# A language-model tower with attention and a routed spline layer on one core: three pieces of work of the first two batches are moved to another place or another queue

## The chip, the cores and the metric

The kernel runs on one core of one Trainium2 chip. The metric is the device time of one execution in microseconds (us). Within the core TensorE (PE in the rows, PEld for its weight loads), VectorE (DVE), ScalarE (ACT) and GpSimd (POOL) work beside each other, and SyncE (SP) issues DMAs.

## The reference, cut to what matters

```python
# x: 16 x 512 token numbers.  Per batch of 512 positions:
h = softpos(concat over two steps(embedding * sqrt(128) + position code, causal conv of width 3))   # 512 x 512
z = layernorm(h)
q, k, v = z @ Wq.T + bq, z @ Wk.T + bk, z @ Wv.T + bv          # 16 heads of 32
h = h + softmax(q @ k.T / sqrt(32)) @ v @ Wout.T + bout
h = h + routed_spline(layernorm(h))     # per token: best of 64 tiles by signs, 8 columns, min and max over all tokens
```

The float32 products with `Wq`, `Wk` and `Wv` are made of three products of rounded parts (`fp32r`): weight hi by value hi, weight lo by value hi, weight hi by value lo. `hi` is the rounded value, and `lo` is what the rounding left.

## The kernel before

A batch is one sequence of 512 positions, and there are 16. All engines run one order of work that is written out by hand: `PLAN` gives 16 slots (steps of attention: 4 head groups by 4 key tiles), and in each slot the score tiles `S`, the stream of score maxima and sums `M` (shown as `x`), and the units of the dense layers `U`. `SLOT_STEPS` adds to it where each unit's evacuation (`E`) comes. The loop over `b` runs from -2 to 16. In `b = -2` only the front of batch 0 is computed (embedding, convolution, the two selection softmaxes). In `b = -1` its layer norm, the transposed rows `ZT0` to `ZT3`, the units `Q0`, `K0`, `Q1`, `K1` and so on run, beside the front of batch 1. So `b = -2` and `b = -1` are a filling stage in which little lies beside a chain of steps, and from `b = 0` on all is overlapped. After the last batch comes a closing stage, the spline layer's tables and sums.

The parts of the filling stage that matter here:

- **Weights.** `weight_parts(k)` (L812, ScalarE) writes the rounded weights `wq_hi`, `wk_hi`, `wv_hi`; `weight_rest(k)` (L996, VectorE) writes `wq_lo`, `wk_lo`, `wv_lo`. `WEIGHT_SLOT = [8, 11, 13]` puts ScalarE's three at slots 8, 11 and 13 of `b = -2`. VectorE does the first two at the same slots, and the third at the end of `prepare()` at slot 0 of `b = -1`. TensorE first reads the value weights in unit `V0`, slot 13 of `b = -1`.
- **Front of batch 0.** TensorE's `SEL1T` transposes the second selection, ScalarE copies it out (`sel_t`, L845), TensorE's `EXT1` multiplies it by the position matrix (L680), ScalarE writes the last quarter of the rows (`h_rest`, L852), VectorE takes statistics (L1059, L1062), GpSimd makes the reciprocal deviation (`ln1`, L1359 to L1362), and VectorE normalises (L1070).
- **Second batch's embedding.** GpSimd gathers its rows after `ln1` (L1335, four indirect DMAs). VectorE's `embed(1)` (L1002) scales them and adds the position code at the end of slot 5, between the lower parts of `ZT1` and `ZT2` (`z_t_lo`, L1032). TensorE's unit `EX` (L638 on `emb`) needs it and comes before `Q0` (L644).
- **Query and key rows to their stacks.** For each head group ScalarE writes the rounded rows `qk_hi` (L866) and VectorE the rest `qk_lo` (L1036). `to_stack` on SyncE sends the four heads' rounded rows (L536, 4 DMAs of 64 KB), the four heads' rests (L539, 4 DMAs), and then a copy of the rounded rows within the stack (L541, 256 KB), after waiting for all rounded rows. ScalarE may not write the next group's `qk_hi` before the stack before it has landed. SyncE's order is `Q0`, `K0`, a spill of the convolution's rows (`out_h`, L525), `Q1`, `K1`, and so on. `k` is the number of the unit: 0 for `Q0`, 1 for `K0`.

Of the kernel before, what the change touches and what calls it, by code (L numbers as in the profile page):

```python
# [39 lines left out]
H, DH = 16, 32  # L40
# [70 lines left out]
SEL_EXP_TILES = [{} for _ in range(SLOTS)]  # L111
SEL_EXP_TILES[7] = {2: (0, 0), 4: (0, 1), 5: (0, 2), 6: (0, 3)}
SEL_EXP_TILES[10] = {2: (1, 0), 3: (1, 1), 4: (1, 2), 5: (1, 3)}
WEIGHT_SLOT = [8, 11, 13]


def order_of_slots():
# [72 lines left out]
def preparing(b, t, slot):  # L190

    return b == -1 and t == slot


def present(n):
    return 0 <= n < B
# [9 lines left out]
def build(nc, io):  # L206
    with ExitStack() as ctx:
# [6 lines left out]
        def sem(name):  # L214
            return ctx.enter_context(nc.semaphore(name))
# [153 lines left out]
        qk_hi_ready = sem("qk_hi_ready")  # L369
        qk_lo_ready = sem("qk_lo_ready")  # L370
        stack_hi = sem("stack_hi")
        q_stack_in = sem("q_stack_in")
        k_stack_in = sem("k_stack_in")
        max_mm = sem("max_mm")
# [116 lines left out]
        def _(sp):  # L491
# [35 lines left out]
            def to_stack(n, g, which):  # L527
                k = n * 8 + 2 * g + which
                stack_in = (q_stack_in, k_stack_in)[which]

                stack = (k_stack if which else q_stack)[:, :, :, :].bitcast(F32)
                hi, lo = (qk_part[p][:, which, :].bitcast(F32) for p in (0, 1))
                again, low = (DH, 2 * DH) if which else (2 * DH, DH)
                sp.wait_ge(qk_hi_ready, k + 1)
                for i in range(HG):
                    sp.dma_start(stack[0:DH, g, i, :], hi[DH * i:DH * (i + 1), :]).then_inc(stack_hi, 16)  # L536
                sp.wait_ge(qk_lo_ready, k + 1)
                for i in range(HG):
                    sp.dma_start(stack[low:low + DH, g, i, :], lo[DH * i:DH * (i + 1), :]).then_inc(stack_in, 16)  # L539
                sp.wait_ge(stack_hi, 64 * (k + 1))  # L540
                sp.dma_start(stack[again:again + DH, g, :, :], stack[0:DH, g, :, :]).then_inc(stack_in, 16)  # L541

            def shift_rows(n, g):
# [262 lines left out]
        def _(act):  # L806
# [26 lines left out]
            def unit(b, name, n):  # L833
                bank = unit_bank(name)
                j = int(name[-1]) if name[-1].isdigit() else 0
                if name == "EX":
                    act.wait_ge(front_mm, 7 * n + 1)
                    wait(act, z_mm, KT * n)
                    a(h_emb[:, 2:2 + T].rearrange("c (p t) -> c t p", t=KT),
                      bank.rearrange("c (t p) -> c t p", t=KT), ACT.Copy).then_inc(h_emb_ready, 1)  # L840
                elif name in ("SEL0T", "SEL1T"):
                    j = int(name[3])
                    act.wait_ge(front_mm, 7 * n + (6 if j else 3))
                    wait(act, front_mm, 7 * n + (5 if j else 0))
                    a(sel_t[:, :], bank, ACT.Copy).then_inc(sel_t_ready, 1)  # L845
                elif name[:3] == "EXT":
                    act.wait_ge(front_mm, 7 * n + (7 if j else 5))
                    wait(act, z_mm, KT * n)
                    out = h_rest[:, 2 * j, :]
                    if j == 0:  # L850
                        out, bank = out.rearrange("c (p t) -> c t p", t=KT), bank.rearrange("c (t p) -> c t p", t=KT)
                    a(out, bank, ACT.Copy).then_inc(ext_ready, 1)  # L852
                elif name == "CONV":
                    act.wait_ge(front_mm, 7 * n + 2)
                    wait(act, z_mm, KT * n)
                    a(h_rest[:, 1, :], bank, ACT.Identity, bias=conv_b[:, 0:1]).then_inc(conv_ready, 1)
                elif name[:2] == "ZT":
                    act.wait_ge(z_mm, KT * n + j + 1)
                    wait(act, k_mm, G * n)
                    wait(act, v_mm, KT * n)  # L860
                    a(z_t[0][:, j, :], bank, ACT.Copy).then_inc(z_hi, 1)
                elif name[0] in "QK":
                    which = "QK".index(name[0])
                    act.wait_ge((q_mm, k_mm)[which], G * n + j + 1)
                    wait(act, (q_stack_in, k_stack_in)[which], 80 * (G * n + j))
                    a(qk_part[0][:, which, :], bank, ACT.Identity, bias=bqk[:, which, j:j + 1]).then_inc(qk_hi_ready, 1)  # L866
                elif name[0] == "V":
                    act.wait_ge(v_mm, KT * n + j + 1)
                    wait(act, attn_mm, 16 * (n - 1) + 12 + j + 1)
                    a(v[:, j, :], bank, ACT.Copy).then_inc(v_ready, 1)  # L870
# [32 lines left out]
            def batch(b):  # L903
                late = None
                for t in range(SLOTS):
# [2 lines left out]
                        prepare()  # L908
                    if b == -2 and t in WEIGHT_SLOT:
                        weight_parts(WEIGHT_SLOT.index(t))  # L910
                    exps = SEL_EXP_TILES[t] if present(b + 2) else {}
                    seen = 0
                    for step in SLOT_STEPS[t]:
# [47 lines left out]
        def _(dve):  # L961
# [8 lines left out]
            def prepare():  # L970

                dve.wait_ge(const_in, 16 * CONST_LOADS)
                vec.tensor_scalar(bqk[:, 0, :], bqk[:, 0, :], SCORE_SCALE, None, ALU.mult)
                vec.reduce_sum(mean_slope[:, :], table[:, 128:256].rearrange("t (j g) -> t j g", g=GRID), X_AXIS).then_inc(setup_vec, 1)
                dve.wait_ge(setup_vec, 3)
                vec.tensor_scalar(tile_sign[:, :], mean_slope[:, :], 0.0, None, ALU.is_lt).then_inc(setup_vec, 1)
                dve.wait_ge(setup_vec, 4)
                vec.scalar_tensor_tensor(tile_sign[:, :], mean_slope[:, :], 0.0, tile_sign[:, :],
                                         ALU.is_gt, ALU.subtract).then_inc(setup_vec, 1)
                for c in range(KT):  # L980
                    last = vec.tensor_scalar(bias_rows[:, c, :], ones[:, :], bv[:, c:c + 1], None, ALU.mult)
                last.then_inc(setup_vec, 1)
                weight_rest(2)

            def biases():

# [182 lines left out]
            def batch(b):  # L1169
                for t in range(SLOTS):  # L1170
# [6 lines left out]
                    for step in SLOT_STEPS[t]:  # L1177
# [20 lines left out]
                        if step == ("S", 3):  # L1198
                            if t in Z_SLOT and present(b + 1):
                                z_tiles(b + 1, Z_SLOT.index(t))  # L1200
                            if t in NORM_SLOT and present(b - 1):
                                normalize(b - 1, NORM_SLOT.index(t))
                        elif step[0] == "E" and present(b + step[2]):
                            unit(b, step[1], b + step[2])
                        elif step[0] == "S" or step[0] == "U":
                            next(between, None)
                    for _ in between:
# [6 lines left out]
                        prepare()  # L1214
                    if preparing(b, t, SLOTS - 1):
                        biases()
                    if b == -2 and t in WEIGHT_SLOT[0:2]:
                        weight_rest(WEIGHT_SLOT.index(t))
                    if t == EMBED_SLOT and present(b + 2):
                        embed(b + 2)  # L1220

            dve.wait_ge(front_in, 16 * FRONT_LOADS)
# [250 lines left out]
```

## Time and profile before

| | us |
|---|---|
| runs of the kernel before | 2049.4, 2049.28, 2044.5 (median 2049.28) |
| the profiled execution, its own time | 2050.5 |
| its span, first to last instruction | 2048.7 |
| TensorE busy in the span | 1864.3 (91%) |
| VectorE, ScalarE busy | 1595.0 (78%), 1595.7 (78%) |
| mean granted TensorE clock | 0.949 |

The profile is one execution. A row of a timeline gives the start, the duration, the engine, the line of the kernel, the operation, what it writes and reads, and in brackets how long the engine had been idle and what released it. A granted clock of 1.0 is 2.4 GHz and 0.5 is 1.2 GHz.

### The profile page before, as it was taken

What the parts mean: (1) busy time and instruction counts of PE and PEld (TensorE: products, weight loads), DVE (VectorE), ACT (ScalarE), POOL (GpSimd) and SP (SyncE); (2) the same over time, 40 slices, a digit from 0 to 9 for tenths busy, and PEclk for the clock granted to TensorE, in tenths of its full rate; (3) what the DMA queues carried; (4) which work ended last, traced back from release to release, by engine and by line L of the source; (5) the groups of instructions that cost most, each with busy time, mean ns of one, the idle gap of its engine ahead of it and who ended that gap; (6) DMA issues with size and microseconds to landing.
All of it is one profiled execution on the core that took longest, in us unless ns stands there. A gap on an engine that the chain in (4) does not pass through costs nothing.

```text
span 2048.7 us, 29378 instructions
## 1 busy us (share of the span) xinstructions
PE 1864.3 (91%) x8044; PEld 1117.4 (55%) x8044; DVE 1595.0 (78%) x3450; ACT 1595.7 (78%) x4084; POOL 726.8 (35%) x1164
## 2 busy tenths in 40 slices
PE   3899999999999999999999999999999999996394
PEld 2556555555555555555555655555555555542283
DVE  5465797978788887979797878879797977775687
ACT  3588897979898888879797978888797978882245
POOL 2010424343333334243524233342425233234357
PEclk7999999999999999999999999999999999988555
DMA  4425252525344342515152433425251524321234
GB/s 150 109 66 127 58 130 55 137 60 130 84 105 108 82 124 66 141 48 136 53 133 76 115 99 89 120 69 140 50 136 47 134 67 101 86 58 42 93 74 95
DMA packets 123700, 194.15 MB, mean 95 GB/s; under 512 B 40208, under 2 KB 44176, under 8 KB 119440
## 3 DMA queue, kind: packets, MB, share of 16 engines
q1 hardware_dynamic: 115728, 187.90, 35.1%
q0 software_dynamic: 7808, 4.36, 1.6%
q8 instruction: 66, 1.08, 0.2%
q14 instruction: 98, 0.80, 0.1%
HBM read 49.89 MB, written 40.53 MB: 44 GB/s over the span
## 4 chain that ended last, share of the span: by engine, by line
PE 59%; DVE 14%; ACT 10%; issue 6%; POOL 4%; SPq 4%; DMA 3%; POOLq 0%; ACTq 0%; DVEq 0%
PE ps_u L644 17%; PE ps_u L695 11%; PE ps_v L747 9%; PE ps_t L734 9%; PE ps_m L718 8%; ACT ps_m L891 4%; ACT prob L930 3%; DVE minus_max L1186 3%; DMA q_stack<-shift_t 2%; POOL out_h L1434 2%; PE ps_u L676 2%; DVE qk_lo L1036 1%; DVE z_t_lo L1032 1%; SPq L608 1%; ACT qk_hi L866 1%
## 5 line engine op out<-in xcount | busy, mean ns | idle before, releaser
L1186 DVE TENSOR_REDUCE minus_max<-ps_m 128x1 f32<-128x512 f32 x1024 | 678.7, 684 | 225.3 <-PE ps_m L718 222.8
L891 ACT ACTIVATE ps_m<-ps_m,minus_max 128x512 f32<-128x512 f32 x1024 | 685.0, 671 | 121.1 <-DVE minus_max L1186 120.8
L930 ACT ACTIVATE prob<-ps_t 128x512 f32<-128x512 f32 x1024 | 588.2, 596 | 142.8 <-PE ps_t L734 139.4
L734 PE MATMUL ps_t<-q_stack,k_stack 98*128 98x512 f32 x1024 | 458.6, 475 | 16.7 <-DMA q_stack<-shift_t 11.6
L718 PE MATMUL ps_m<-k_stack,q_stack 96*128 96x512 f32 x1024 | 419.1, 448 | 11.4 <-ACT ps_m L891 9.7
L734 PEld LDWEIGHTS ps_t<-q_stack,k_stack 98*128 98x128 f32 x1024 | 186.8, 190 | 257.8 <-issue 172.0
L747 PE MATMUL ps_v<-prob,v 128*32 128x512 f32 x2048 | 305.4, 614 | 0.8 <-DVE attn_t L1090 0.5
L718 PEld LDWEIGHTS ps_m<-k_stack,q_stack 96*128 96x128 f32 x1024 | 192.7, 191 | 137.2 <-ACT ps_m L891 66.7
L695 PE MATMUL ps_u<-wo,attn_t 128*128 128x512 f32 x512 | 257.8, 599 | 3.7 <-DVE attn_t L1090 3.7
L1397 POOL TENSOR_TENSOR sign<-sign,slope_sign 128x512 bf16<-128x512 bf16 x64 | 74.1, 1158 | 417.5 <-ACT sign L901 417.4
L891 ACT ACTIVATION_READ_ACCUMULATOR ps_m<-ps_m,minus_max 128x1 f32 x1024 | 218.6, 214 | 0.0
L1403 POOL TENSOR_TENSOR xf<-xf,onehot 128x512 f32<-128x512 f32 x64 | 69.0, 1078 | 286.8 <-DVE tile_idx L1136 286.8
L1036 DVE SCALAR_TENSOR_TENSOR qk_lo<-ps_u,bqk,qk_hi 128x512 fp32r<-128x512 f32 x128 | 95.7, 747 | 70.5 <-ACT qk_hi L866 70.5
L1420 POOL TENSOR_TENSOR back_h<-back_h,bout 128x512 f32<-128x512 f32 x64 | 80.2, 1285 | 196.7 <-DMA back_h<-out_h 196.7
L695 PEld LDWEIGHTS ps_u<-wo,attn_t 128*128 128x128 f32 x512 | 96.6, 191 | 64.9 <-issue 45.8
L747 PEld LDWEIGHTS ps_v<-prob,v 128*32 128x32 f32 x2048 | 50.7, 109 | 133.9 <-issue 90.1
L644 PE MATMUL ps_u<-z_t_hi,wk_hi 128*128 128x512 f32 x256 | 103.7, 405 | 19.8 <-DVE qk_lo L1036 19.8
L866 ACT ACTIVATE qk_hi<-ps_u,bqk 128x512 fp32r<-128x512 f32 x128 | 88.5, 691 | 23.3 <-PE ps_u L644 18.0
L644 PE MATMUL ps_u<-z_t_hi,wq_hi 128*128 128x512 f32 x256 | 103.1, 403 | 1.0 <-DVE z_t_lo L1032 1.0
L644 PE MATMUL ps_u<-wv_hi,z_t_hi 128*128 128x512 f32 x256 | 102.8, 401 | 0.0
L644 PE MATMUL ps_u<-z_t_hi,wq_lo 128*128 128x512 f32 x256 | 101.7, 397 | 0.0
L644 PE MATMUL ps_u<-z_t_lo,wq_hi 128*128 128x512 f32 x256 | 101.2, 395 | 0.0
(186 smaller groups left out, 3142.6 us busy)
## 6 DMA issues: line engine op xcount, KB each, us to landing
out_h<-back_h SPq DMA_DIRECT2D x88, 256.0 KB, 2.8
q_stack<-qk_hi SPq DMA_DIRECT2D x256, 64.0 KB, 2.0
q_stack<-qk_lo SPq DMA_DIRECT2D x256, 64.0 KB, 2.0
q_stack<-q_stack SPq DMA_DIRECT2D x64, 256.0 KB, 3.0
k_stack<-qk_hi SPq DMA_DIRECT2D x256, 64.0 KB, 2.0
k_stack<-qk_lo SPq DMA_DIRECT2D x256, 64.0 KB, 2.0
k_stack<-k_stack SPq DMA_DIRECT2D x64, 256.0 KB, 3.4
recip<-recip_rows SPq DMA_DIRECT2D x256, 64.0 KB, 2.4
```

The lines of the kernel that those rows point to most:

```text
L644: last = mm(out, lhs(a), rhs(w), start=(c == 0 and a == w), stop=(c == KT - 1 and w == 1))
L695: last = mm(bank, attn_t[:, part, j * P:(j + 1) * P], wo[:, part, :], start=(part == 0), stop=(part == KT - 1))
L718: mm(bank, q_stack[0:SCORE_ROWS, sg, i, qt * P:(qt + 1) * P], k_stack[0:SCORE_ROWS, sg, i, :], start=True, stop=True).then_inc(max_mm, 1)
L734: mm(ps_t[:, i % 2, :], k_stack[0:SHIFT_ROWS, g, i, kt * P:(kt + 1) * P], q_stack[0:SHIFT_ROWS, g, i, :], start=True, stop=True).then_inc( ...
L747: last = mm(ps_v[DH * i:DH * (i + 1), :], v[:, kt, DH * hh:DH * (hh + 1)], prob[:, i, :], start=(kt == 0), stop=(kt == KT - 1))
L866: a(qk_part[0][:, which, :], bank, ACT.Identity, bias=bqk[:, which, j:j + 1]).then_inc(qk_hi_ready, 1)
L891: a(bank, bank, ACT.Exp, bias=minus_max[:, g % 2, s:s + 1], accum_out=exp_sum[:, g % 2, s:s + 1]).then_inc(exp_sum_ready, 1)
L930: a(prob[:, i, :], ps_t[:, i % 2, :], ACT.Exp).then_inc(prob_ready, 1)
L1036: vec.scalar_tensor_tensor(qk_part[1][:, which, :], bank, bqk[:, which, j:j + 1], qk_part[0][:, which, :].bitcast(F32), ALU.add, ALU.subtr ...
L1186: vec.tensor_reduce(minus_max[:, mg % 2, k:k + 1], stream_bank(step), X_AXIS, ALU.max, negate=True).then_inc(max_ready, 1)
L1397: gp.tensor_tensor(s, s, slope_sign[:, :], ALU.mult).then_inc(signed_ready, 1)
L1420: gp.tensor_tensor(back_h[:, r, :], back_h[:, r, :], bout[:, :], ALU.add).then_inc(bout_added, 1)
```

## The change

Three pieces of the filling stage are placed elsewhere. Nothing is computed that was not before, and nothing is left out.

1. ScalarE's `wv_hi` goes from slot 13 of `b = -2` to slot 3 of `b = -1`, and VectorE's `wv_lo` from `prepare()` to behind unit `EX` of `b = -1`.
2. In `b = -1`, `embed(1)` stands behind the lower part of `ZT3` instead of behind that of `ZT1`.
3. The rounded rows of `K0` of batch 0 are sent by ScalarE, straight behind its own `qk_hi`, on a semaphore of their own (`first_hi`). SyncE sends the rests and the copy.

```diff
-WEIGHT_SLOT = [8, 11, 13]
+WEIGHT_SLOT = [8, 11]
+VALUE_SLOT = 3
...
+        first_hi = sem("first_hi")
...
-                sp.wait_ge(qk_hi_ready, k + 1)
-                for i in range(HG):
-                    sp.dma_start(stack[0:DH, g, i, :], hi[DH * i:DH * (i + 1), :]).then_inc(stack_hi, 16)
+                if k != 1:
+                    sp.wait_ge(qk_hi_ready, k + 1)
+                    for i in range(HG):
+                        sp.dma_start(stack[0:DH, g, i, :], hi[DH * i:DH * (i + 1), :]).then_inc(stack_hi, 16)
...
-                sp.wait_ge(stack_hi, 64 * (k + 1))
+                if k == 1:
+                    sp.wait_ge(first_hi, 64)
+                else:
+                    sp.wait_ge(stack_hi, 64 * (k + (k == 0)))
...
+                    if name == "K0" and n == 0:
+                        act.wait_ge(qk_hi_ready, 2)
+                        for i in range(HG):
+                            nc.scalar.dma_start(k_stack[0:DH, 0, i, :].bitcast(F32), qk_part[0][DH * i:DH * (i + 1), 1, :].bitcast(F32)).then_inc(first_hi, 16)
...
+                    if preparing(b, t, VALUE_SLOT):
+                        weight_parts(2)
...
-                weight_rest(2)
...
+                            if b == -1 and step[1] == "ZT3":
+                                embed(b + 2)
+                            if b == -1 and step[1] == "EX":
+                                weight_rest(2)
...
-                    if b == -2 and t in WEIGHT_SLOT[0:2]:
+                    if b == -2 and t in WEIGHT_SLOT:
                         weight_rest(WEIGHT_SLOT.index(t))
-                    if t == EMBED_SLOT and present(b + 2):
+                    if t == EMBED_SLOT and present(b + 2) and b != -1:
                         embed(b + 2)
```

How the instructions stand (line numbers of the kernel that is listed; the changed kernel's are up to some 20 higher). ScalarE, from the end of the first batch's front to the first units of the second step, before:

```order
L852 ACTIVATE h_rest<-ps_u 128x4x128 [waits front_mm]
L812 ACTIVATE wv_hi<-attn_t 128x2048 [waits wv_in]
L845 ACTIVATE sel_t<-ps_u 128x512 [waits front_mm]
L852 ACTIVATE h_rest<-ps_u 128x512 [waits front_mm]
L861 ACTIVATE z_t_hi<-ps_u 128x512 [waits z_mm,const_in]
```

And ScalarE in the changed kernel, the same place and on to the first key unit:

```order
L858 ACTIVATE h_rest<-ps_u 128x4x128 [waits front_mm]
L851 ACTIVATE sel_t<-ps_u 128x512 [waits front_mm]
L858 ACTIVATE h_rest<-ps_u 128x512 [waits front_mm]
L818 ACTIVATE wv_hi<-attn_t 128x2048 [waits wv_in,const_in]
L867 ACTIVATE z_t_hi<-ps_u 128x512 [waits z_mm] x4
...
L872 ACTIVATE qk_hi<-ps_u,bqk 128x512 [waits k_mm]
L876 DMA k_stack<-qk_hi 32x512 [waits qk_hi_ready]
L876 DMA k_stack<-qk_hi 32x512 x3
L862 ACTIVATE h_rest<-ps_u,conv_b 128x512 [waits z_mm,front_mm]
```

`wv_hi` has gone from ahead of `sel_t` to behind the last `h_rest` of batch 0, and the four DMAs of `K0` stand between its `qk_hi` and the evacuation of batch 1's convolution.

VectorE in `b = -1`, from the bias rows to `Q0`, before and then in the changed kernel:

```order
L981 TENSOR_SCALAR xf<-ones,bv 128x128 x4
L996 SCALAR_TENSOR_TENSOR wv_lo<-attn_t,wv_hi 128x2048 [waits weight_hi]
...
L1032 TENSOR_TENSOR z_t_lo<-ps_u,z_t_hi 128x512 [waits z_hi] x2
L1002 SCALAR_TENSOR_TENSOR emb<-emb,posenc 128x512 [waits rows_in]
L1032 TENSOR_TENSOR z_t_lo<-ps_u,z_t_hi 128x512 [waits z_hi] x2
L1011 TENSOR_REDUCE sel_stat<-emb 128x4 [waits emb_ready]
```

```order
L1043 TENSOR_TENSOR z_t_lo<-ps_u,z_t_hi 128x512 [waits z_hi] x4
L1013 SCALAR_TENSOR_TENSOR emb<-emb,posenc 128x512 [waits rows_in]
L1022 TENSOR_REDUCE sel_stat<-emb 128x4 [waits emb_ready]
L1023 TENSOR_SCALAR sel_stat<-sel_stat 128x4 [waits front_vec]
L1007 SCALAR_TENSOR_TENSOR wv_lo<-attn_t,wv_hi 128x2048 [waits weight_hi]
L1047 SCALAR_TENSOR_TENSOR qk_lo<-ps_u,bqk,qk_hi 128x512 [waits qk_hi_ready]
```

The embedding has moved behind all four `z_t_lo`, and `wv_lo` to just ahead of the rest of `Q0`. The orders of TensorE and of GpSimd are the same in both kernels.

## Rows read from the trace of the kernel before

**Rows 1.** The page: TensorE's busy time; its granted clock in 40 slices.
```profile
PE 1864.3 (91%) x8044; PEld 1117.4 (55%) x8044; DVE 1595.0 (78%) x3450; ACT 1595.7 (78%) x4084; POOL 726.8 (35%) x1164
...
PEclk7999999999999999999999999999999999988555
```

**Rows 2.** Timeline, 24 to 35 us, all engines: start, duration, engine, line, operation.
```profile
27.08 1.95 ACT L812 ACTIVATE wv_hi<-attn_t 128x2048 fp32r<-128x2048 f32 x1
...
28.89 0.61 ACT L845 ACTIVATE sel_t<-ps_u 128x512 f32<-128x512 f32 x1
29.18 1.27 DVE L1054 BATCH_NORM_STATS2 stats<-h_rest 128x6 f32<-128x512 f32 x2
...
31.73 0.60 ACT L852 ACTIVATE h_rest<-ps_u 128x512 f32<-128x512 f32 x1 [2.23 <-PE ps_u L680]
...
33.56 0.25 POOL L1359 TENSOR_SCALAR scr<-mv 128x4 f32<-128x4 f32 x1 [25.94 <-DVE mv L1062]
...
34.81 2.27 DVE L996 SCALAR_TENSOR_TENSOR wv_lo<-attn_t,wv_hi 128x2048 fp32r<-128x2048 f32 x1
```

**Rows 3.** Chain of waits, the gather's piece: start, duration, what.
```profile
43.06 2.56 DMA emb<-in_emb_table,token_ids
```

**Rows 4.** Timeline, 45 to 48 us: transposed rows, embedding, unit EX.
```profile
45.26 0.60 ACT L861 ACTIVATE z_t_hi<-ps_u 128x512 fp32r<-128x512 f32 x1 [0.26 <-PE ps_u L638]
45.64 0.69 DVE L1002 SCALAR_TENSOR_TENSOR emb<-emb,posenc 128x512 f32<-128x512 f32 x1 [1.71 <-DMA emb<-in_emb_table,token_ids]
46.25 1.28 DVE L1032 TENSOR_TENSOR z_t_lo<-ps_u,z_t_hi 128x512 fp32r<-128x512 f32 x2
...
47.08 1.09 PE L638 MATMUL ps_u<-ident,emb 128*128 128x128 f32 x4 [1.85 <-DVE z_t_lo L1032]
```

**Rows 5.** Timeline of SyncE's queue, 49 to 70 us.
```profile
49.32 0.33 SPq L525 DMA_DIRECT2D out_h<-h_emb  x1
53.84 2.49 SPq L536 DMA_DIRECT2D q_stack<-qk_hi  x4
56.38 4.04 SPq L539 DMA_DIRECT2D q_stack<-qk_lo  x4
...
61.10 2.49 SPq L536 DMA_DIRECT2D k_stack<-qk_hi  x4
...
66.80 0.58 SPq L525 DMA_DIRECT2D out_h<-h_rest  x1
67.42 2.69 SPq L536 DMA_DIRECT2D q_stack<-qk_hi  x4
```

**Rows 6.** Timeline, 55 to 82 us, ScalarE and TensorE beside that queue.
```profile
55.88 0.69 ACT L866 ACTIVATE qk_hi<-ps_u,bqk 128x512 fp32r<-128x512 f32 x1 [0.52 <-PE ps_u L644]
...
58.45 0.69 ACT L856 ACTIVATE h_rest<-ps_u,conv_b 128x512 f32<-128x512 f32 x1 [1.89 <-PE ps_u L676]
...
65.71 0.60 PE L638 MATMUL ps_u<-ident,sel 128*128 128x128 f32 x4
65.91 0.69 ACT L866 ACTIVATE qk_hi<-ps_u,bqk 128x512 fp32r<-128x512 f32 x1 [6.77 <-PE ps_u L644]
...
75.77 0.69 ACT L866 ACTIVATE qk_hi<-ps_u,bqk 128x512 fp32r<-128x512 f32 x1 [1.83 <-DMA q_stack<-q_stack]
...
81.54 0.69 ACT L866 ACTIVATE qk_hi<-ps_u,bqk 128x512 fp32r<-128x512 f32 x1 [2.19 <-DMA k_stack<-k_stack]
```

**Rows 7.** Windows: span, PE, PEld, DVE, ACT, POOL busy; granted clock, DMA share, GB/s.
```profile
30.00:32.00 2.00, 1.70 (x2) 0.12 (x1) 0.45 (x1) 0.27 (x1) 0.00 (x0) 0.50 0.00 0
...
52.00:54.00 2.00, 2.00 (x9) 1.58 (x8) 0.15 (x1) 0.87 (x2) 0.00 (x0) 0.82 0.00 0
```

**Rows 8.** Timeline of TensorE: two matmuls of Q0, and two of K0.
```profile
51.81 0.63 PE L644 MATMUL ps_u<-z_t_hi,wq_hi 128*128 128x512 f32 x1
52.23 0.62 PE L644 MATMUL ps_u<-z_t_hi,wq_lo 128*128 128x512 f32 x1
...
53.16 0.39 PE L644 MATMUL ps_u<-z_t_hi,wk_lo 128*128 128x512 f32 x1
53.39 0.39 PE L644 MATMUL ps_u<-z_t_lo,wk_hi 128*128 128x512 f32 x1
```

## The prediction, made before the changed kernel was run

> **What bounds the kernel now.** The page is read first: TensorE is busy for 91% of the span [rows 1]. Of the 40 slices of the granted clock, of some 51 us each, only the first and those near the end are below nine tenths. So the kernel has a long stage paced by TensorE, a filling stage and a closing stage, and the change touches the first 82 us alone. Per batch nothing is removed, so whatever it gains comes once, and behind the filling stage the rest of the program is moved as a whole: no later step waits for a fixed hour. That is why I read the timeline and not shares of busy time.
>
> The timeline shows two chains in that stage. The first runs from ScalarE's `sel_t` through `EXT1`, the last quarter of the rows and GpSimd's steps to the gather and the normalised rows [rows 2, 3]. TensorE does two matmuls in 30 to 32 us and has half its clock. The second begins with `Q0`: SyncE's queue sends 8 DMAs and a copy per unit, at 0.63 us each, nearly without a gap [rows 5], and ScalarE waits for its landings twice, 1.83 us before the `qk_hi` at 75.77 and 2.19 us before that at 81.54 [rows 6].
>
> **The change, part by part.**
>
> *Value weights.* ScalarE does `wv_hi` from 27.08 for 1.95 us, and only then `sel_t`, at 28.89 [rows 2]. Without it `sel_t` can start at 27.08: 28.89 - 27.08 = **1.81 us** earlier. It is on the chain, for `h_rest` at 31.73 has waited 2.23 us for TensorE, which waited for `sel_t`, and GpSimd's first step at 33.56 has waited 25.94 us. What could be late next: VectorE's statistics of the other quarters end at 29.18 + 1.27 = 30.45, and the last quarter would now be ready at 31.73 + 0.60 - 1.81 = 30.52, so all of it passes, by 0.07 us. The constants that `prepare` waits for are in: the DMA engines move nothing from 30 to 32 us [rows 7]. `wv_hi` in its new place (1.95 us from 30.5) ends near 32.5; ScalarE's next work comes near 40. Its price is nothing, and without that idle stretch it would be 1.95 us. `wv_lo` (2.27 us, [rows 2]) leaves 34.81, where VectorE had until 38.6 to wait for GpSimd, so this gives nothing, and comes behind unit `EX`, near 48.4 to 50.7, ahead of the rest of `Q0`, which VectorE can't do before TensorE and ScalarE are at about 53.8 [rows 5]. Nothing too.
>
> *Embedding.* I work in the old kernel's hours. The gather's rows land at 45.62 [rows 3], and VectorE embeds at 45.64, then does two `z_t_lo` from 46.25 to 47.53; TensorE starts `EX` at 47.08 [rows 4]. Now VectorE is not held by the gather: the last `z_t_lo` can start when its `z_t_hi` is there, 45.26 + 0.60 = 45.86, the embedding follows 0.61 later (the spacing of 45.64 and 46.25), at 46.5, and ends at 47.2. `EX`, which stands ahead of `Q0` on TensorE, begins at about 47.26. That is **0.18 us later**. The gather moves by the same 1.81 us, as it stands behind GpSimd's steps, so it is not late. If it came 0.9 us late, it would hold only `EX`, as before.
>
> *K0's rounded rows.* SyncE loses 4 issues, 2.49 + 0.04 = 2.53 us [rows 5]. After the copy of `Q0` the rests of `K0` go at 61.10 instead of 63.63, the spill at 64.27 instead of 66.80, and SyncE is free at 64.9. But the next rows to send are those of `Q1`, and ScalarE has them at 65.91 + 0.69 = 66.60, behind TensorE [rows 6]. They went at 67.42. So 67.42 - 66.62 = **0.80 us** of the 2.53 is left, plus up to 0.2 where the issues of 67.42 took 2.69 us and may now take 2.49. This goes on: the landing for which ScalarE waits at 75.77, and the one at 81.54, come that much earlier, and the waits of 1.83 and 2.19 us are longer than it. I take 0.85. On ScalarE, its own `qk_hi` ends at 56.57; four issues priced as SyncE's end at 59.1, so the convolution's `h_rest` goes from 58.45 to 59.1 [rows 6]. Its first reader on TensorE's path is the transposing at 65.71, so 6 us cover it. Its spill has SyncE's turn at 64.27: covered. The issue price on ScalarE's queue is not in this trace, since no DMA is issued there. The nearest rows are SyncE's: 0.33 us for a DMA alone (49.32), and 4.04 - 3 x 0.63 = 2.15 us for the longest in the stretch, the last of the four at 56.38. I take 0.63 with the gap, the price of the same transfer. At 2.15 ScalarE is free at 65.2 and `h_rest` ends at 65.9, 0.2 us late, so the bounds of this are 0 and 0.2 us.
>
> The Trainium skill says, in DMA: Bandwidth & Descriptors, "Issuing engines are not separate DMA queues", that issuing from several engines saves only the sequencer's time. That is what is counted here. The same page, in "Queues, rings and completion order", says that SP and ACT have no descriptor generator of their own; by this the issues of ScalarE from 56.6 and of SyncE from 56.4 would hold each other up, and the 0.85 would be 0. The trace has rows on either side. A DMA behind others takes 0.58 (the spill at 66.80), one alone 0.33 (49.32), so something behind the queue fills up. Yet the first `qk_hi` issue of 53.84, after a pause of 4 us, has the same 0.6 as the rest.
>
> *TensorE's clock.* It is at half (1.2 GHz) from 26 us on, and rises in the window 52 to 54 (0.82 [rows 7]); matmuls start 0.42 us apart before and 0.23 after [rows 8], and TensorE had worked without a pause since 47.08. If the rise comes 1.63 us earlier with the work, it costs nothing. If it stays at its old hour, 52.66, the first 1.5 us of `K0` run at half and lose 0.75. Then `Q1` is as much later, and that eats the 0.80 above. If it came right at the start of `Q0`, its 12 matmuls would gain 12 x (0.42 - 0.23) = 2.3. I take no change.
>
> The sum: -1.81 + 0.18 - 0.85 = **-2.5 us**, against the profiled execution 2050.5 - 2.5 = 2048.0. That execution lies 1.2 above the median of the three runs, so I forecast 2049.28 - 2.5 = **2046.8**. A measurement of this kernel can tell about 0.3%, or 6.1 us, from no change: the three runs are 4.9 us apart. So the forecast is: faster in the trace, the same in the time.
>
> **The rivals.**
>
> *Two issuing engines hold each other up, or the clock rises at its old hour.* Either leaves the second chain where it was. For it: the spill's 0.58 against 0.33. Against: the first issue at 53.84. Gain 1.81 - 0.18 = 1.6, time 2047.7. Chance 0.27.
>
> *The clock rises early or the closing stage runs better.* Gain 2.5 + 2.3 = 4.8, time 2044.5; with the spread of the runs such a time can pass the 6.1 us. Against it is that TensorE is as thinly used before 47 us as it was. Chance 0.13.
>
> *The parts cancel.* If VectorE's statistics are late by a gap that I don't see, or the gather doesn't follow (its token numbers come on SyncE's queue behind VectorE's `prepare`), the 1.81 is lost at `EX`; with the 0.18 and no gain on the queue the time is 2049.5. Chance 0.06.
>
> *ScalarE is held by its new queue, and the kernel is slower.* The place is between `K0` and the convolution's `h_rest`. TensorE's transposing at 65.71 needs that copy, so the four issues have 65.71 - 0.69 - 56.6 = 8.4 us, or 2.1 each. From there each further us of an issue costs 4, and above 2.7 each it is slower than before. With 4 us each, near twice the longest seen, 16 - 8.4 = 7.6 late: -1.6 + 7.6 = +6, time 2055.3. For it: a queue that is used for the first time. Against: no issue in these rows is over 2.15, and it would have to be all four. Chance 0.04.
>
> **How the numbers follow.** The forecast has 0.50, and its own spread with it. The terms alone give 2044.5 to 2049.5; the runs of one kernel lay 4.8 below and 0.1 above their median, and a new median may be off by 2 to 3 us either way. The range is therefore 2042.0 to 2051.0; it leaves out the slower rival and the outer part of that spread. Faster by over 0.3% (below 2043.1) takes the early clock and a low draw, 0.12; slower by over 0.3% takes the last rival, 0.03; within 0.3% 0.85.
>
> **What would show it.** Right: `sel_t` at about 27.1, GpSimd's first step at 31.8, `EX` at 45.4 and not at 47.1, four issues on ScalarE's queue of about 0.6 each from 55 us on, `Q1`'s rows sent at 65.0 (67.42 less 2.4), and the `qk_hi` of 81.54 at about 79.0. The stack rows of any later batch should stand 2 to 3 us earlier. Wrong: issues on SyncE's queue that stretch above 1 us while ScalarE issues; `Q1` still sent right behind the spill; the last quarter's statistics waiting; or a filling stage that is 2.5 us shorter and a total that moves by more than 6, which would then come from the clock in the long or the closing stage.

## The result and the profile after

The changed kernel has a median of 2044.3 us where the kernel before has 2049.3 us beside it (20 runs of each), a ratio of 0.9976 with a 95% interval of 0.9967 to 0.9986. That is 2.9 to 6.8 us less: the interval leaves out "no change", the gain stays within the 0.3% of the forecast, and it is twice the 2.5 us that were forecast. The profiled execution took 2048.6 us.

The page first, with TensorE's busy time, its granted clock in 40 slices, and the queue that ScalarE now has:
```profile
PE 1865.0 (91%) x8044; PEld 1116.0 (55%) x8044; DVE 1596.8 (78%) x3450; ACT 1595.7 (78%) x4084; POOL 726.1 (35%) x1164
...
PEclk7999999999999999999999999999999999998655
...
q10 hardware_dynamic: 192, 0.26, 0.1%
```
Busy times are those of [rows 1] within 2 us, so what was gained is idle time, and the place to look for it is the first 80 us, where the edits lie. This is the timeline of the changed kernel, 26 to 36 us, the part that answers to [rows 2]:
```profile
26.64 1.10 ACT L858 ACTIVATE h_rest<-ps_u 128x512 f32<-128x512 f32 x1
...
27.50 0.67 ACT L851 ACTIVATE sel_t<-ps_u 128x512 f32<-128x512 f32 x1
...
30.40 0.60 ACT L858 ACTIVATE h_rest<-ps_u 128x512 f32<-128x512 f32 x1 [2.23 <-PE ps_u L686]
30.89 1.90 ACT L818 ACTIVATE wv_hi<-attn_t 128x2048 fp32r<-128x2048 f32 x1
...
32.23 0.25 POOL L1374 TENSOR_SCALAR scr<-mv 128x4 f32<-128x4 f32 x1 [24.65 <-DVE mv L1073]
...
32.56 1.04 POOL L1355 TENSOR_TENSOR rstd<-scr,expo 128x4 f32<-128x4 f32 x1
...
33.69 0.19 POOL L1356 TENSOR_TENSOR scr<-rstd 128x4 f32<-128x4 f32 x1
...
35.09 0.24 POOL L1377 TENSOR_SCALAR shift<-shift 128x4 f32<-128x4 f32 x1
```
The same steps of GpSimd in the kernel before, from its timeline (the prediction had read the first step, and not these):
```profile
33.89 1.04 POOL L1340 TENSOR_TENSOR rstd<-scr,expo 128x4 f32<-128x4 f32 x1
35.02 2.13 POOL L1341 TENSOR_TENSOR scr<-rstd 128x4 f32<-128x4 f32 x1
37.23 0.20 POOL L1342 TENSOR_TENSOR scr<-scr 128x4 f32<-128x4 f32 x1
```
One multiplication of 4 numbers in each partition, the second of the chain, took 2.13 us before and takes 0.19 now. In the kernel before it stands beside VectorE's `wv_lo`, 34.81 to 37.08 [rows 2], and ends 0.07 us behind it. Its neighbours take 0.2 us, so 1.94 us of it was waiting, inside an instruction that counts as busy.

The next stretch, 41 to 57 us, answers to [rows 4 to 6]:
```profile
42.56 0.69 DVE L1043 TENSOR_TENSOR z_t_lo<-ps_u,z_t_hi 128x512 fp32r<-128x512 f32 x1 [0.16 <-ACT z_t_hi L867]
43.17 0.68 DVE L1013 SCALAR_TENSOR_TENSOR emb<-emb,posenc 128x512 f32<-128x512 f32 x1
...
43.91 1.12 PE L644 MATMUL ps_u<-ident,emb 128*128 128x128 f32 x4 [2.01 <-DVE emb L1013]
...
48.91 0.69 ACT L872 ACTIVATE qk_hi<-ps_u,bqk 128x512 fp32r<-128x512 f32 x1 [2.72 <-PE ps_u L650]
...
52.35 3.66 ACTq L876 DMA_DIRECT2D k_stack<-qk_hi  x4
56.11 0.69 ACT L862 ACTIVATE h_rest<-ps_u,conv_b 128x512 f32<-128x512 f32 x1 [3.79 <-issue]
61.66 0.69 ACT L872 ACTIVATE qk_hi<-ps_u,bqk 128x512 fp32r<-128x512 f32 x1 [4.87 <-PE ps_u L650]
...
76.27 0.69 ACT L872 ACTIVATE qk_hi<-ps_u,bqk 128x512 fp32r<-128x512 f32 x1 [2.19 <-DMA k_stack<-k_stack]
```
And SyncE's queue beside it:
```profile
49.62 2.49 SPq L539 DMA_DIRECT2D q_stack<-qk_hi  x4
52.16 3.83 SPq L542 DMA_DIRECT2D q_stack<-qk_lo  x4
56.04 0.59 SPq L547 DMA_DIRECT2D q_stack<-q_stack  x1
56.67 2.53 SPq L542 DMA_DIRECT2D k_stack<-qk_lo  x4
```
`K0`'s rounded rows go from ScalarE while SyncE sends the rests of `Q0`; SyncE's copy of `Q0` is followed at once by the rests of `K0`. The `qk_hi` of 61.66 is that of `Q1`; SyncE is free before it, so its rows leave with it, at 62.37.

Executions start up to 1.2 us apart, so I set the hours (start times) of each against a mark that no edit here moves: the start of ScalarE's first `h_rest` (26.21 us before, 26.64 in the changed kernel). "Steps begin" and "last step" are GpSimd's (`scr<-mv`, the last `shift`), `K2` is the `qk_hi` that waits for `K0`'s copy (81.54 in [rows 6]), "batch 2" its embedding on VectorE. Worked out from the timelines of all runs:
```
us from h_rest    steps begin  last step     EX  qk_hi(Q0)  Q1 sent     K2  batch 2
before                   7.35      12.15  20.87      26.92    41.21  55.33   111.44
changed                  5.59       8.45  17.27      22.27    35.73  49.63   105.70
e11 changed again        5.33       8.19  17.05      23.02    36.52  50.34   107.62
e1 value weights         5.57       8.43  17.48      23.47    37.11  51.23   107.34
e2 wv_lo moved           7.35      10.21  18.95      24.12    38.38  52.45   110.94
e3 wv_hi moved           5.58      10.37  18.98      24.63    38.79  52.86   110.95
e4 wv_lo in four         7.35      12.36  21.04      26.92    40.42  54.42   110.50
e5 embedding alone       7.35      12.14  21.02      26.92    40.83  54.94   111.04
e6 SyncE sends K0        5.40       8.26  17.11      22.99    36.48  50.37   106.50
e7 4 matmuls             5.41       8.27  16.75      22.78    36.28  50.10   107.45
e8 4 + 1                 5.59       8.45  16.85      21.88    35.35  49.29   105.38
e9 4 + 1 + 2             5.41       8.27  16.30      19.75    33.20  47.04   103.12
e10 one input            5.59       9.58  18.21      24.20    38.49  52.61   108.67
```
By the first two rows, the changed kernel gains 1.76 us at GpSimd's first step, 3.70 at its last, 3.60 at `EX`, 4.65 at `qk_hi(Q0)`, 5.48 at `Q1`'s rows, 5.70 at `K2` and 5.74 at batch 2. The 1.94 between the first and the last step was not in my sum at all. It is not the only surprise: 1.05 between `EX` and `qk_hi(Q0)` wasn't there either.

### The profile page after: what moved, and what is told of

It is laid out like the page before. It is cut to its first block, busy times and chain, and to the rows that moved or that the text cites. A ratio compares the mean times of both kernels' runs of the same rounds, so it can differ in the third digit from the quotient of the medians.

```text
span 2046.8 us, 29378 instructions
## 1 busy us (share of the span) xinstructions
PE 1865.0 (91%) x8044; PEld 1116.0 (55%) x8044; DVE 1596.8 (78%) x3450; ACT 1595.7 (78%) x4084; POOL 726.1 (35%) x1164
## 3 DMA queue, kind: packets, MB, share of 16 engines
q8 instruction: 66, 1.08, 0.2%
## 4 chain that ended last, share of the span: by engine, by line
PE 59%; DVE 15%; ACT 10%; issue 6%; POOL 4%; DMA 3%; SPq 3%; POOLq 0%; ACTq 0%; DVEq 0%
PE ps_u L650 17%; PE ps_u L701 11%; PE ps_v L753 9%; PE ps_t L740 9%; PE ps_m L724 8%; ACT ps_m L901 4%; DVE minus_max L1197 4%; ACT prob L942 3%; DMA q_stack<-shift_t 2%; POOL out_h L1449 2%; PE ps_u L682 2%; DVE qk_lo L1047 1%; DVE z_t_lo L1043 1%; SPq L614 1%; ACT qk_hi L872 1%
## 5 line engine op out<-in xcount | busy, mean ns | idle before, releaser
L650 PE MATMUL ps_u<-wv_hi,z_t_lo 128*128 128x512 f32 x256 | 101.9, 398 | 0.0
L650 PE MATMUL ps_u<-wv_lo,z_t_hi 128*128 128x512 f32 x256 | 101.4, 396 | 0.0
```

The source lines that it names most:

```text
L650: last = mm(out, lhs(a), rhs(w), start=(c == 0 and a == w), stop=(c == KT - 1 and w == 1))
```

## The experiments

Two theories of the 1.94 us. **The block:** while VectorE's `wv_lo` runs, GpSimd gets no access to SBUF, so the step that it meets lasts as long. **The start:** the step was slow for another reason (a first use of its data, say), and the gain came from elsewhere. A third question is the clock, as the 1.05 us lie in `Q0`'s matmuls. The time of a single execution scatters by 5 us either way, so where a kernel ran once only, I read the hours of the table and not its time.

### The value weights, together and one by one

`e1_value_weights`, the kernel before with the value weights' part of the change alone:
```
-                    if b == -2 and t in WEIGHT_SLOT:
+                    if b == -2 and t in WEIGHT_SLOT[0:2]:
                         weight_parts(WEIGHT_SLOT.index(t))
+                    if preparing(b, t, 3):
+                        weight_parts(2)
...
-                weight_rest(2)
...
+                            if b == -1 and step[1] == "EX":
+                                weight_rest(2)
```


> Both halves of the value weights moved, nothing else. Times from the start of ScalarE's first h_rest (26.21 in the kernel before, 26.64 in the changed one). Port theory (VectorE's 128x2048 wv_lo holds GpSimd off while it runs): GpSimd's first step of ln1 at +5.5 instead of +7.35, its last at +8.4 instead of +12.15, none of its steps but the power over 0.3 us, unit EX at +17.2 (before +20.87). Theory of the prediction (only the 1.81 us of sel_t counts): GpSimd's last step at +10.3, EX at +19.1.

A single execution: 2042.6 us, beside 2053.2 of the kernel before. The last step comes 3.72 us earlier, `EX` 3.39, `K2` 4.10, batch 2 4.10. Up to `EX` that is nearly all of the changed kernel's gain (3.60); at `K2` it is 4.10 of 5.70, and most of the rest is the clock, for `Q0` takes 5.25 us here and 4.24 in the changed kernel.

`e2_lo_only` has only the last two pieces of that diff (`wv_lo` moved), `e3_hi_only` only the first (`wv_hi` moved).

> Only wv_lo moved behind EX; wv_hi stays ahead of sel_t. Port theory: GpSimd's first step stays at +7.35, its second multiply (L1341) takes 0.2 instead of 2.13 us, the last step is at +10.2, EX about 1.9 earlier, at +18.9. Theory of the prediction: VectorE had slack there, so the last step stays at +12.15 and EX at +20.87.

> Only wv_hi moved behind the last h_rest; wv_lo stays in prepare. Port theory: GpSimd's first step at +5.6, but one of its steps takes 2 us again while wv_lo runs, last step at +10.3, EX at +19.1. A rival that the long step was a chance event of one execution: no step over 0.3 us but the power, last step at +8.5, EX at +17.3.

GpSimd's timeline in `e2_lo_only`:
```profile
33.47 1.04 POOL L1341 TENSOR_TENSOR rstd<-scr,expo 128x4 f32<-128x4 f32 x1
34.60 0.19 POOL L1342 TENSOR_TENSOR scr<-rstd 128x4 f32<-128x4 f32 x1
```
And the timeline of `e3_hi_only`, where `wv_lo` stays in `prepare` and comes as much earlier as everything else:
```profile
33.47 2.27 DVE L998 SCALAR_TENSOR_TENSOR wv_lo<-attn_t,wv_hi 128x2048 fp32r<-128x2048 f32 x1
33.68 2.13 POOL L1343 TENSOR_TENSOR scr<-rstd 128x4 f32<-128x4 f32 x1
```
The slow step goes with `wv_lo` and comes back with it. Moving `wv_lo` alone brings the last step 12.15 - 10.21 = 1.94 us forward and `EX` 1.92; moving `wv_hi` alone brings them 1.78 and 1.89 forward. At the last step the two add up to the 3.72 of both. The block stands and the other theory falls. Their times, 2056.7 and 2047.0 us in a single execution each, say nothing: both kernels stand at the same hour at batch 2. (There they lead by 0.5 us only, where they led by 2.88 and 2.47 at `K2`: that stretch took 56.1 us in most executions and 58.5 and 58.1 in these two. The changed kernel has 56.1 and 57.3 in its two executions, so this is scatter and not an edit.)

### What holds GpSimd

`e4_lo_quarters` leaves `wv_lo` in its old place, in four instructions. If the block lasts only for an instruction, GpSimd gets a turn after the first piece.
```
-                weight_rest(2)
+                dve.wait_ge(weight_hi, 3)
+                for c in range(KT):
+                    last = vec.scalar_tensor_tensor(wv[1][:, c, :], attn_t[:, c, :], 1.0, wv[0][:, c, :].bitcast(F32),
+                                                    ALU.mult, ALU.subtract)
+                last.then_inc(weight_lo, 1)
```


> The kernel before, with wv_lo in prepare cut into four pieces of 512 columns. Port theory with a hold for one whole instruction: a step of GpSimd waits for one piece at most, 0.6 us, then gets its turn, so L1341 and its followers take up to 0.6 to 0.8 us each while the pieces run, and the last step lies between +10.3 and +12.2. If GpSimd has to wait until VectorE's queue is empty, it is at +12.2 as before, in one step of 2.1 us or more. Without a port effect: +12.15 too, but with the 2.13 us in the same place, whatever the cut.

Its timeline:
```profile
34.63 2.48 DVE L985 SCALAR_TENSOR_TENSOR wv_lo<-attn_t,wv_hi 128x512 fp32r<-128x512 f32 x4
34.84 2.33 POOL L1345 TENSOR_TENSOR scr<-rstd 128x4 f32<-128x4 f32 x1
37.25 0.20 POOL L1346 TENSOR_TENSOR scr<-scr 128x4 f32<-128x4 f32 x1
```
Four pieces take 2.48 us, and the step 2.33: it got no turn between pieces that follow one another without a gap, and the last step is 0.21 later than before (12.36 against 12.15). A single execution: 2045.6 us.

`e10_one_input` puts work with one operand in that place of `e1_value_weights`; its result is overwritten before anybody reads it.
```
                 last.then_inc(setup_vec, 1)
+                dve.wait_ge(weight_in[2], 16)
+                vec.tensor_scalar(z_t[1][:, :, :], attn_t[:, :, :], 1.0, None, ALU.mult)
```


> e1 with a VectorE instruction of the same tile size, but one operand from SBUF (a multiply of the 128x2048 value weights by 1 into rows that are overwritten later), where wv_lo stood. If GpSimd is held off by any long VectorE instruction on SBUF, its second multiply takes as long as that instruction, 1 to 2.2 us, and its last step is at +9.5 to +10.3. If only two SBUF operands do it, all steps stay at 0.2 us and the last at +8.4.

Its timeline:
```profile
32.56 2.17 POOL L1345 TENSOR_TENSOR rstd<-scr,expo 128x4 f32<-128x4 f32 x1
...
33.48 1.21 DVE L986 TENSOR_SCALAR z_t_lo<-attn_t 128x2048 fp32r<-128x2048 f32 x1
34.82 0.19 POOL L1346 TENSOR_TENSOR scr<-rstd 128x4 f32<-128x4 f32 x1
```
This holds GpSimd too: the power step takes 2.17 us in place of 1.04, although it began 0.92 us before VectorE's instruction. The last step comes at 9.58 in place of 8.43, so 1.21 us on VectorE cost 1.15 on the chain. A single execution: 2046.4 us.

### The embedding

`e5_embed_only`, this part of the change alone:
```
                             unit(b, step[1], b + step[2])
+                            if b == -1 and step[1] == "ZT3":
+                                embed(b + 2)
...
-                    if t == EMBED_SLOT and present(b + 2):
+                    if t == EMBED_SLOT and present(b + 2) and b != -1:
```


> Only embed(1) moved behind the four z_t_lo. Times from ScalarE's first h_rest. My theory: GpSimd as before (last step at +12.15), EX 0.15 to 0.2 us later, at +21.05; the rest of the filling stage later by the same, less or more by where the clock rises. Rival (the embedding held the transposed rows): EX earlier than +20.87.

`EX` comes at 21.02 against 20.87, 0.15 us later; a single execution, 2050.7 us beside 2049.3. But beside `e1_value_weights` the change has `EX` at 17.27 against 17.48, which is earlier. VectorE's timeline in `e1_value_weights` shows why:
```profile
42.18 0.69 DVE L1003 SCALAR_TENSOR_TENSOR emb<-emb,posenc 128x512 f32<-128x512 f32 x1 [2.04 <-DMA emb<-in_emb_table,token_ids]
42.79 1.28 DVE L1033 TENSOR_TENSOR z_t_lo<-ps_u,z_t_hi 128x512 fp32r<-128x512 f32 x2
```
The gather's rows are embedded 7.61 us behind GpSimd's last step there (42.18 - 26.14 - 8.43), where it was 45.64 - 26.21 - 12.15 = 7.28 before, and VectorE in the old order waits for them with two `z_t_lo` behind it. The difference lies in GpSimd's first gather issue, which took 1.44 us in this execution and 1.08 before. It is not the shorter chain that makes it long: the changed kernel has 1.45 in its first execution and 1.08 in `e11_changed_again`, at the same distance from the last step. So `e1_value_weights` alone is no fair neighbour. From the last step to `EX`, the old order takes 8.61 to 8.74 us in the five executions with the short issue (before, e2, e3, e4, e10) and 9.05 in the one with the long; the new order takes 8.82 to 8.88, with either (the changed kernel, e5, e6, e11). The new place costs 0.1 to 0.2 us, and would be worth about as much only where the gather is late.

### Who sends K0's rows

`e6_sync_sends` is the changed kernel with SyncE sending them again:
```
-                if k != 1:
+                if True:
...
-                if k == 1:
-                    sp.wait_ge(first_hi, 64)
-                else:
-                    sp.wait_ge(stack_hi, 64 * (k + (k == 0)))
+                sp.wait_ge(stack_hi, 64 * (k + 1))
...
-                    if name == "K0" and n == 0:
...
```


> The changed kernel with K0's rounded rows sent by SyncE again. From qk_hi of Q0 on: Q1's rows are sent 13.6 us behind qk_hi of Q0 starts +0.7, as before (before 67.42 - 53.13 = 14.29, changed 62.37 - 48.91 = 13.46), so about 14.3; the qk_hi of K2 28.4 us behind instead of 27.36. Total 0.8 to 1.0 us above the changed kernel, within its spread, some 4 us (0.2%) below the kernel before. Rival, two queues hold each other up: no difference at both marks.

The median of 12 runs is 2045.6 us, a ratio to the kernel before of 0.9983 (0.9970 to 0.9995). SyncE's queue in it:
```profile
54.24 1.13 SPq L544 DMA_DIRECT2D q_stack<-q_stack  x1
55.41 2.49 SPq L539 DMA_DIRECT2D k_stack<-qk_hi  x4
```
From `qk_hi(Q0)` to `Q1`'s rows it has 13.49 us, as the changed kernel has (13.46). I expected a difference, and there is none in this execution, which is what I had written down for two queues that hold each other up. The rows give another reason: in the kernel before, four issues took 4.04 us in place of 2.49, 1.55 more [rows 5]; here the queue loses only 0.54, as the copy took 1.13 us where it took 0.59 in the changed kernel. Over all runs, the eight executions in which SyncE sends `K0`'s rows have 14.29, 13.64, 14.26, 14.16, 13.50, 13.91, 13.49 and 14.29 us, mean 13.94; the five in which ScalarE does have 13.45 to 13.50. So this part takes away a scatter of 0 to 0.8 us, 0.46 in the mean, down to the hour at which ScalarE has `Q1`'s rows. Times cannot show it: the two kernels' intervals overlap.

### TensorE's clock

`Q0` takes 5.31 us from its first matmul to `qk_hi(Q0)` before and 4.24 in the profiled execution of the change. Windows of 2 us, changed kernel (span, busy PE, PEld, DVE, ACT, POOL, granted clock, DMA share, GB/s):
```profile
44.00:46.00 2.00, 2.00 (x7) 1.81 (x8) 1.97 (x3) 0.94 (x1) 0.00 (x0) 0.50 0.00 0
46.00:48.00 2.00, 2.00 (x7) 1.56 (x7) 0.97 (x1) 0.19 (x1) 0.00 (x0) 0.69 0.34 131
```
`e11_changed_again` is the changed kernel once more, with no edit.

> The changed kernel once more, beside e9 on the same chip. Filling stage from ScalarE's first h_rest: GpSimd's last step +8.45, EX +17.3 (17.1 to 17.5), Q0 to qk_hi(Q0) anywhere from 4.2 to 5.3 if the clock's rise is not tied to the work, 4.2 again if it is; Q1's rows sent 13.5 behind qk_hi(Q0). Total about 4 to 5 us below the kernel before.

Its median of 12 runs is 2045.2 us, ratio 0.9980 (0.9968 to 0.9993). The window in question, with the clock at half where the execution above had 0.69:
```profile
46.00:48.00 2.00, 2.00 (x6) 1.52 (x6) 0.00 (x0) 0.00 (x0) 0.00 (x0) 0.50 0.28 106
```
Its `Q0` takes 5.21 us though `EX` begins at 17.05. So the early rise was this execution's and not the change's: with the same orders, the clock comes up about 1 us sooner or later relative to the work. In the ten executions without added matmuls `Q0` took 4.24 to 5.31 us, 5.00 in the mean, and the kernel before and the changed one happened to be the two ends.

Three kernels then ask what a full clock at `Q0` would be worth. They are the changed kernel with added TensorE matmuls whose output nobody reads. `e7_filled_pe` has four of them ahead of the transposed rows:
```
+                    if preparing(b, t, 0):
+                        for _ in range(4):
+                            mm(ps_v[:, :], ident[:, :], posenc[:, :, :].rearrange("p t c -> p (t c)"), start=True, stop=True)
                     for step in SLOT_STEPS[t]:
```


> The changed kernel with four float32 matmuls of 128x512 put on TensorE behind EXT1, in the idle stretch before the transposed rows; they write a bank that nobody reads then. If TensorE's clock follows its own work, it is at full when Q0 starts or early in it, and Q0 to qk_hi(Q0) shrinks from 4.24 us (changed: 44.67 to 48.91) to about 2.8; EX at the same place. Total 1 to 2 us below the changed kernel. If the clock does not follow or falls again before Q0, nothing changes.

`e8_filled_more` has one more ahead of `EX`, and `e9_filled_most` has these four, one of half the width ahead of `ZT2`, and two ahead of `EX`:
```
                         elif step[0] == "U" and present(b + step[2]):
+                            if b == -1 and step[1] == "ZT2":
+                                mm(ps_v[:, 0:256], ident[:, :], posenc[:, 0:2, :].rearrange("p t c -> p (t c)"), start=True, stop=True)
+                            if b == -1 and step[1] == "EX":
+                                for _ in range(2):
+                                    mm(ps_v[:, :], ident[:, :], posenc[:, :, :].rearrange("p t c -> p (t c)"), start=True, stop=True)
```


> As e7, with one more such matmul ahead of EX, where TensorE waits some 2 us for the embedding. At full clock it takes about 0.9 us and is hidden; at half 1.7, hidden too. The clock is more surely at full in Q0 than in e7: Q0 to qk_hi(Q0) 2.8 us. Total 1 to 2 us below the changed kernel.

> As e8, with two matmuls ahead of EX instead of one and a short one (256 columns) ahead of ZT2, so that TensorE has no pause over about 1 us between 37 and 44 us. If the clock falls back in the pauses, as the transposes of e7 and the rest of Q0 in e8 suggest, Q0 to qk_hi(Q0) is now 2.8 to 3.2 us (changed 4.24, e8 4.62, all at half 5.1). If it falls in spite of that, 4.2 to 5.3 as in every run so far. Total 1 to 2 us below the changed kernel in the first case.

TensorE's timeline in `e7_filled_pe`:
```profile
28.79 4.55 PE L714 MATMUL ps_v<-posenc,ident 128*128 128x512 f32 x8
35.97 0.33 PE L644 MATMUL ps_u<-ident,h_emb 128*128 128x128 f32 x1 [2.62 <-DVE h_rest L1084]
...
38.13 0.45 PE L644 MATMUL ps_u<-ident,h_emb 128*128 128x128 f32 x1 [1.07 <-DVE z_t_lo L1046]
...
42.97 0.78 PE L650 MATMUL ps_u<-z_t_hi,wq_hi 128*128 128x512 f32 x1
```
And in `e9_filled_most`:
```profile
39.26 1.88 PE L750 MATMUL ps_v<-posenc,ident 128*128 128x512 f32 x4
41.78 0.66 PE L644 MATMUL ps_u<-ident,emb 128*128 128x128 f32 x4 [0.64 <-DVE emb L1021]
42.19 0.47 PE L650 MATMUL ps_u<-z_t_hi,wq_hi 128*128 128x512 f32 x1
```
In `e7_filled_pe` the transposed rows begin at full clock and fall back at the third block (0.45 us in place of 0.33), so `Q0` takes 5.27 us. In `e8_filled_more` it takes 4.62. In `e9_filled_most` no pause from 36 us on is above 1 us, the clock stays, and `Q0` takes 3.04 us. The window in which `e7_filled_pe` loses it, there and then in `e9_filled_most`, with the granted clock third from the end:
```profile
37.00:38.00 1.00, 0.06 (x1) 0.00 (x0) 0.71 (x2) 0.75 (x2) 0.70 (x2) 0.77 0.02 4
...
37.00:38.00 1.00, 0.56 (x4) 0.16 (x2) 0.64 (x2) 0.81 (x2) 0.73 (x1) 1.00 0.28 66
```
The lead over the changed kernel's first execution is kept to batch 2, 103.12 against 105.70. Of these 2.58 us, 0.97 are there at `EX` already, as the transposed rows run at full clock too.

Times: 2043.4 us (6 runs, ratio 0.9973, 0.9960 to 0.9987), 2042.1 (12 runs, 0.9964, 0.9952 to 0.9977) and 2040.0 (9 runs, 0.9959, 0.9946 to 0.9971). The last has the lowest median. Its interval overlaps that of the changed kernel, but beside `e11_changed_again`, which ran on the same chip in the same round, none of its nine runs is above 2043.3 us, and more than half of the other's twelve are. That the pauses let the clock fall is what these three kernels suggest, in one profiled execution each.

## Why the prediction was right and where it failed

**The whole.** 2044.3 us lies in the range and within 0.3% of the kernel before, as forecast. But the range, 2042.0 to 2051.0, holds the time of the kernel before too, so it would have held with no gain at all: that the number came out says little for the mechanism. The gain was 5.0 and not 2.5 us. The sum of what this pair of traces holds without the clock's luck, 1.76 + 1.94 - 0.10 + 0.83 + 0.22 = 4.65 us, lies between the 5.0 of the medians and the 4.4 of `e11_changed_again` (2049.6 - 2045.2). Of the signs that I had named, set back by the 0.43 us between the two marks, `sel_t` came at 27.07 (forecast 27.1) and GpSimd's first step at 31.80 (31.8); then `EX` came at 43.48 (45.4), `Q1`'s rows at 61.94 (65.0) and `K2` at 75.84 (79.0). The prediction holds up to GpSimd's first step and loses 1.94 us behind it.

**`wv_hi`, 1.81 us: right.** `sel_t` came 1.82 earlier and GpSimd's first step 1.76, and `wv_hi` lies in ScalarE's idle stretch at no price. VectorE's statistics of the quarters before passed (29.61 + 1.27 = 30.88 against 31.00 for the last quarter's copy). The margin is as thin as forecast: in `e11_changed_again`, where `EXT1` took 1.70 us in place of 2.05, the copy was there first and VectorE went on without a wait.

**`wv_lo` out of `prepare`, "so this gives nothing": the step that failed.** It gave 1.94 us. I asked what VectorE had to wait for and found slack there. But an instruction of VectorE with 2048 elements in each partition also stops GpSimd, and GpSimd was the chain. The row that shows it, 2.13 us for a step whose neighbours take 0.2, was in the trace of before and I did not look behind GpSimd's first step. The Trainium skill, in SBUF — State Buffer, "SBUF: two separate sides", has it that VectorE and GpSimd take turns at a shared port pair, that the lock is exclusive, "not a bandwidth split", and that two SBUF inputs on VectorE are enough to take it. `wv_lo` has two such inputs, and the traces agree: 2.13 us beside 2.27. With the 1.94 us of these rows the sum would have been 4.4 us, and the forecast 2044.8. The same page of the skill also has the lock held for one instruction by whichever engine starts first. Two runs here show more than that, or something else: of four instructions in a row each next one went ahead of GpSimd too (2.33 us of 2.48), and a power step that had begun 0.92 us earlier was held all the same (2.17 us in place of 1.04), where the measurement decides. The recorded spans of GpSimd are rough, so the second may be how the span is recorded; the 1.15 us later end of the chain is not.

**The embedding, 0.18 us later: right.** It was 0.15 alone and 0.10 in the changed kernel. "The gather moves by the same 1.81 us, so it is not late" held but for a scatter: GpSimd's first gather issue took 1.42 to 1.45 us in four executions (the first of the changed kernel, e1, e7, e8) and 1.08 in the other nine, the second of the changed kernel among them. In `e1_value_weights` that made the rows 0.3 us late; why it happens stays open.

**`K0`'s rows, 0.85 us: right in this pair, and a scatter in general.** `Q1`'s rows were sent 0.83 us nearer to `qk_hi(Q0)`, `K2` 1.05 nearer. But the 4.04 us that I took from [rows 5] as the queue's price hold a stall that other executions have in part or not at all. The mean at `Q1`'s rows is nearer to 0.5.

**The clock, no change: right in the mean, wrong in the profiled pair.** It stayed with the work in `e11_changed_again` (5.21 us against 5.31), and gave 1.07 by luck in the other execution. Its price bound of 2.3 us for a rise at the start of `Q0` came out as 5.31 - 3.04 = 2.27 in `e9_filled_most`.

**The rivals.** Two issuing engines do not hold each other up: ScalarE's four issues took 0.60, 0.71, 0.61 and 1.65 us, beside SyncE's of 0.59 and one of 1.93. The sign that I had named, an issue of SyncE above 1 us while ScalarE issues, did show, but it does not tell: the kernel before has one of 2.13 us in the same place while ScalarE issues nothing. The Trainium skill's rule in DMA: Bandwidth & Descriptors, "Issuing engines are not separate DMA queues", that a second issuing engine saves the sequencer's time alone, agrees with that. The four took 3.66 us together and pushed `h_rest` to 56.11, which nobody missed: ScalarE's next work, the `qk_hi` of 61.66, had waited 4.87 us for TensorE. The kernel was not slower, and its parts did not cancel. The rival of an early clock gave a time of 2044.5, 0.2 from the median; that is luck, as the early rise was in one of two executions, and 1.94 us came from elsewhere.

**The single execution.** The profiled times, 2048.6 and 2050.5 us, are 1.9 apart although batch 2 stands 5.3 us earlier in hours of the span (132.34 against 137.65). The lead on VectorE's embeddings shrinks to 1.2 us by batch 15 (1589.20 against 1590.38), while `e9_filled_most` has 6.5 there (1583.86). The long stage scatters by some us within one execution; only the medians show that the lead is kept.

## What to carry to other kernels

When work moves off one engine, ask not only what that engine waits for but which engine runs short steps beside it, and look for steps far above their neighbours' time: the hold of 1.94 us here is counted as busy and is on no list of waits. An edit priced at nothing needs the rows of both engines. And a gap in a queue should be read in several executions before it is sold as a gain.

## What the runs showed of the hardware that was not expected

An instruction of VectorE on 128x2048 held a short GpSimd step beside it until it was done: with two operands it took 2.27 us and cost the chain 1.94 us (`wv_lo`), with one operand it took 1.21 us and cost 1.15 us (`e10_one_input`). Cut in four pieces without a gap, it did not let GpSimd in (0.2 us worse).

All 13 executions have one pause in the DMA issues at the start of the second chain, 0.5 to 1.9 us over the 0.59 of an issue. Where ScalarE issues too, both engines' issues can pause together, as ScalarE's last and SyncE's end at the same 56.0 us here. From narrow windows of the changed kernel's timeline:
```profile
54.06 1.93 SPq L542 DMA_DIRECT2D q_stack<-qk_lo  x1
...
54.36 1.65 ACTq L876 DMA_DIRECT2D k_stack<-qk_hi  x1
```
The kernel before has it with SyncE alone (first line). In `e9_filled_most` (the other two) SyncE pauses while ScalarE's issues beside it take 0.60 us:
```profile
58.29 2.13 SPq L539 DMA_DIRECT2D q_stack<-qk_lo  x1
...
47.84 1.93 SPq L539 DMA_DIRECT2D q_stack<-qk_hi  x1
...
49.30 0.60 ACTq L884 DMA_DIRECT2D k_stack<-qk_hi  x1
```
The pause ends 6.9 to 7.6 us after `qk_hi(Q0)` begins in twelve executions and 4.5 us after it in `e9_filled_most`. So the second issuing engine is not its cause. What the cause is stays open.

TensorE's granted clock, at 1.00 after four added matmuls, was still 1.00 behind a pause of 2.6 us in both `e7_filled_pe` and `e9_filled_most`. In `e7_filled_pe` it then fell to 0.50 between 37 and 38 us, in a pause of 1.07 us; in `e9_filled_most` an added matmul shortens that pause to 0.63 us, and it stayed at 1.00. With seven extra matmuls that nobody reads the median ratio to the kernel before is 0.9959, against 0.9976 and 0.9980 in the two measurements without them: 0.0017 and 0.0021 of 2049 us, or 3.5 and 4.3 us.
